# An LSTM and a state-space layer on one core: the convolution along time as matmuls with scaled weights, and seeds fetched 8 steps at a time

## The chip, the core and the metric

One core of one Trainium2 chip (trn2). The metric is device time in microseconds, the median of three runs: 2042.8 us before (2041.85 to 2042.94). Engines: PE (TensorE, matmul; PEld its weight loads), DVE (VectorE), ACT (ScalarE), POOL (GpSimd), SP (SyncE, which issues the DMAs here).

## The reference

Two layers run over 8 sequences of 512 steps and 512 features, each added to its input. The first is an LSTM whose start state is `cond`:

```python
a = xw_t + prev_h @ Wh            # xw = x @ Wx + b, 4 gates of 512
next_c = sigmoid(f) * prev_c + sigmoid(i) * tanh(g)
next_h = sigmoid(o) * tanh(next_c)
x = x + hs
```

The second takes that sum. Its convolution has 8 taps, and the weights of a tap are one row of `cond` (tap k, feature d: `cond[k, d]`):

```python
conv = conv_b + sum(x_pad[:, k:k + L, :] * conv_w[k, 0] for k in range(8))
proj = conv @ Wp + bp             # 128 columns
B_t, C_t = softplus(proj[..., :64]), tanh(proj[..., 64:])
u = x @ Ws + bs
state = decay * state + dt * B_t * u_t    # along time, 64 numbers a sequence
x = x + (C_t * state) @ Wo + bo
```

Everything is float32 at the entry and the exit.

## The kernel before

**The recurrence.** The loop over t runs 512 steps. In step t PE (`recur`, L403 to 418) multiplies the hidden state, split into an fp16 high and a low part (`hb`), by `Wh`, split in the same way (`whi`, `wlo`), into two PSUM banks, `recA` and `recB`: eight groups of eight matmuls, four of which stand on different column strips and run at the same time, so that the trace shows them as `x4`. The banks are not cleared: ACT has written into them beforehand the step's projected input, the *seed* (`seeds`, L547). DVE transposes a bank (`open_`, L701), adds high and low (L707), ACT takes the tanh of all gates (L624), DVE makes the cell (L712, L717), ACT its tanh (L634), POOL the new hidden state in float32 (L371), DVE its high part (L723) and its low part (L729). The low part releases PE for step t + 1. The two halves of the features (q = 0, 1) are interleaved. Every four steps DVE adds the hidden states to `yt` (`output`, L738).

**Work beside it.** After its part of step t each engine runs `beside(t)`, in program order, so that what is late in it delays the step after. The steps in which a job stands are written out by lists (`conv_when`, `post_when`, `u_when`, `bc_when`, `out_when`). Blocks are TB = 32 steps, groups are TT = 16:

- the projection of x for the next group on PE: four transposes (L382, "X" in the prediction) in steps 1 to 4 of a group, then 52 matmuls of 512 columns in four tiles of 12 (L400, "P") and one for the bias (L397, "B"). A planner hands the 52 to the first 13 steps of a group: `load_of` counts what else PE has in a step, two units for each listed job, and the lowest level at which all 52 fit gives each step its number (L254 to 276). ACT evacuates each tile (`x_rows`, L536), SP writes it to a scratch tensor (`rows_out`) and reads it back in the order of the steps (`rows_back`), four DMAs a tile, into one of two slots of `seed`. ACT evacuates the transposes (L529, L533), and DVE takes the low part of x (`x_low`, L675) in steps 6 and 7 of a group.
- the convolution of a finished block on DVE: 32 calls, one for each tap and each 128 features, over 256 columns (8 sequences x 32 steps), two a step in steps 1 to 16 after the block (`conv`, L748 to 764), into `cv`. The first tap of each is a `tensor_scalar` (L761), the others multiply and add to `cv` (L764).
- the projection of `cv` by `wp` on PE, four matmuls into the bank `pbc` (`y_bc`, L434 to 441); u = x @ Ws in four more (`y_u`).
- from step 19 after the block, two jobs a step (`post`): on ACT the evacuation of u, |p|, max(p, 0), sigmoid and tanh; on DVE the rest of the softplus (reciprocal in four parts, a series of seven terms, L771 to 793), the drive (L800), eight scans along time, one for a sequence (L809), and C times state (L818).
- the output of a block in two halves: transposes of `yt` (L448) and two matmuls by `woa` (L455) into the bank `po`, ACT's copy (L601) and SP's store (L352).

The last block is cut into two pieces of 16 steps, and for it and the block before it the jobs are denser (`MANY`), since nothing but the end waits behind them. The last piece's convolution is done in two parts, so that only part of it lies behind the last step.

A fp32 matmul call (L439, L455) shows in the trace as two PE instructions, so as `x2`.

**SP** runs one queue: for each t the load of x, the tiles' stores and their reading back, the outputs, each with its waits. `rows_back` waits (for its first tile) until the slot that it writes has been read to the end, `rows_out` until ACT has written the tile.

## Time and profile before

| | us |
|---|---|
| median of 3 runs (lowest, highest) | 2042.8 (2041.85, 2042.94) |
| the profiled execution's own time | 2045.69 |
| its span, first to last instruction | 2043.9 |
| from the start to the first transpose of the loop | 69.7 |
| PE busy (share of the span) | 1633.8 (80%) |
| DVE busy | 1616.9 (79%) |
| ACT busy | 1059.2 (52%) |
| POOL busy | 332.8 (16%) |
| mean granted share of TensorE's clock (2.4 GHz is 1) | 0.977 |

Busy time says little here: two engines are near 80%, and the steps form a ring in which each waits for the other. What counts is the time from one step to the next, read from the starts of the transposes of `recA` (L701, one each step), and the idle time ahead of each engine's part of the ring. The loop's first transposes start at 69.66 us, the last step's at 2022.61.

### The profile page before, as it was taken

The numbers are of one execution on the slowest core, as the hardware profiler recorded it, in microseconds if no ns is written. First come the engines' busy times: TensorE is split into PE (matmuls) and PEld (weight loads), VectorE is DVE, ScalarE is ACT, GpSimd is POOL, SyncE is SP. The second block draws the span as 40 slices with busy tenths as digits, with TensorE's granted clock in tenths as the row PEclk, the third lists the DMA queues.
The fourth block names the chain that finished last, engine by engine and source line by source line (L and its number), as shares of the span: only waits on it lengthen the run. The fifth ranks groups of instructions, "written<-read, shape, count | busy, mean of one in ns | idle before, by whom it ended". The sixth has DMA issues, their size and how long they took to land.

```text
span 2043.9 us, 88540 instructions
## 1 busy us (share of the span) xinstructions
PE 1633.8 (80%) x35298; PEld 1114.4 (55%) x35298; DVE 1616.9 (79%) x7457; ACT 1059.2 (52%) x4054; POOL 332.8 (16%) x1542
## 2 busy tenths in 40 slices
PE   4677888888788888878888887888878788887765
PEld 2455555555555555555555555555555555555543
DVE  8467878787887878888787887878788787878787
ACT  3455555555555555555555555555545555554432
POOL 0111111111111111111111111111111111111110
PEclk9899999999999999999999999999999999999976
DMA  5211111111111111111111111111111111111100
GB/s 186 73 35 45 42 49 49 41 44 46 40 59 48 49 39 40 48 44 60 44 49 44 34 49 49 58 41 49 39 44 49 49 54 41 47 39 39 49 13 12
DMA packets 111957, 98.55 MB, mean 48 GB/s; under 512 B 12097, under 2 KB 86389, under 8 KB 111030
## 3 DMA queue, kind: packets, MB, share of 16 engines
q1 hardware_dynamic: 111544, 92.89, 14.6%
q8 instruction: 278, 4.55, 1.0%
q14 instruction: 135, 1.11, 0.2%
HBM read 50.90 MB, written 41.94 MB: 45 GB/s over the span
## 4 chain that ended last, share of the span: by engine, by line
DVE 53%; ACT 19%; PE 16%; POOL 5%; issue 5%; DMA 0%; SPq 0%; DVEq 0%; POOLq 0%; ACTq 0%
DVE tr L701 19%; PE recA L413 11%; DVE pre L707 9%; DVE cvot L764 7%; ACT act L624 6%; POOL h L371 5%; ACT tc L634 5%; ACT recB L551 5%; DVE hb L729 4%; PE recB L413 3%; DVE prod L712 3%; ACT osc L630 2%; DVE acc L788 2%; DVE acc L775 1%; DVE yt L738 1%
## 5 line engine op out<-in xcount | busy, mean ns | idle before, releaser
L413 PE MATMUL recA<-whi,hb 128*16 128x256 f16 x8176 | 520.4, 276 | 353.7 <-DVE hb L729 350.9
L624 ACT ACTIVATE act<-pre 128x64 f32<-128x64 f32 x1024 | 262.8, 257 | 916.7 <-DVE pre L707 899.5
L413 PEld LDWEIGHTS recA<-whi,hb 128*16 128x16 f16 x8176 | 201.2, 88 | 609.6 <-DVE hb L729 555.3
L413 PE MATMUL recB<-wlo,hb 128*16 128x256 f16 x8176 | 520.8, 276 | 0.0
L413 PE MATMUL recB<-whi,hb 128*16 128x256 f16 x8176 | 520.8, 276 | 0.0
L413 PE MATMUL recA<-wlo,hb 128*16 128x256 f16 x8176 | 519.3, 276 | 0.0
L371 POOL TENSOR_TENSOR h<-osc,tc 128x16 f32<-128x16 f32 x1024 | 227.1, 222 | 504.9 <-ACT tc L634 504.9
L701 DVE STREAM_TRANSPOSE tr<-recA 128x256 f32<-128x256 f32 x512 | 227.7, 445 | 102.6 <-PE recA L413 98.5
L365 POOL TENSOR_SCALAR osc<-act 128x16 f32<-128x16 f32 x512 | 104.9, 205 | 1186.8 <-ACT act L624 1186.8
L712 DVE SCALAR_TENSOR_TENSOR prod<-act 128x32 f32<-128x32 f32 x1024 | 196.6, 192 | 121.7 <-ACT act L624 121.7
L723 DVE TENSOR_TENSOR hb<-osc,tc 128x16 f16<-128x16 f32 x1024 | 178.5, 174 | 84.3 <-ACT tc L634 82.6
L707 DVE TENSOR_TENSOR pre<-tr 128x64 f32<-128x64 f32 x1024 | 229.2, 224 | 17.6
L551 ACT ACTIVATE recA<-seed,mask 128x256 f32<-128x256 f32 x512 | 236.1, 461 | 10.6 <-DMA seed<-xw_rows 10.6
L729 DVE TENSOR_TENSOR hb<-h,hb 128x16 f16<-128x16 f32 x1024 | 179.8, 176 | 72.4 <-POOL h L371 6.4
L551 ACT ACTIVATE recB<-seed,mask 128x256 f32<-128x256 f32 x512 | 235.7, 460 | 0.0
L701 DVE STREAM_TRANSPOSE tr<-recB 128x256 f32<-128x256 f32 x512 | 229.1, 447 | 5.3 <-PE recB L413 5.2
L400 PE MATMUL pw<-wxh,xh 128*128 128x512 f32 x512 | 225.8, 441 | 9.1 <-DVE wxl L687 9.1
L400 PE MATMUL pw<-wxl,xh 128*128 128x512 f32 x512 | 219.8, 429 | 0.0
L413 PEld LDWEIGHTS recB<-wlo,hb 128*16 128x16 f16 x8176 | 206.8, 91 | 21.5
L413 PEld LDWEIGHTS recB<-whi,hb 128*16 128x16 f16 x8176 | 206.7, 91 | 21.4
L400 PE MATMUL pw<-wxh,xl 128*128 128x512 f32 x512 | 217.9, 426 | 0.0
L413 PEld LDWEIGHTS recA<-wlo,hb 128*16 128x16 f16 x8176 | 203.4, 89 | 11.5
(117 smaller groups left out, 1920.4 us busy)
## 6 DMA issues: line engine op xcount, KB each, us to landing
xw_rows<-xs SPq DMA_DIRECT2D x128, 256.0 KB, 2.2
seed<-xw_rows SPq DMA_DIRECT2D x512, 64.0 KB, 2.8
xn<-in_x_dram SPq DMA_DIRECT2D x32, 256.0 KB
out_dram<-cvot SPq DMA_DIRECT2D x32, 256.0 KB, 2.9
seed<-in_L_cond_Wh_dram SPq DMA_DIRECT2D x4, 1024.0 KB, 10.0
yt<-in_L_cond_Wx_dram SPq DMA_DIRECT2D x8, 256.0 KB, 5.4
cvot<-in_L_cond_Wx_dram SPq DMA_DIRECT2D x8, 256.0 KB, 4.1
wp<-in_L_cond_Wp_dram SPq DMA_DIRECT2D x1, 256.0 KB
```

Of the source, the lines that this page charges most:

```text
L365: pool.tensor_scalar(osc[0][:, :], act[0][:, 2, :], 1.0, SC, ALU.add, ALU.mult).then_inc(s_os[0], 1)
L371: pool.tensor_tensor(h32[:, 2 * q:2 * q + 2, t % HS, :], osc[q][:, :].rearrange("p (c b) -> p c b", c=2), tc[q][:, :].rearrange("p (c b) - ...
L400: pe.matmul(pw[c % 2][:, :], xx[:, g % 2, k, :], wxm[w][:, k, c, :, :, :], start=(k == 0 and part == 0), stop=False)
L413: ins = pe.matmul(rec[half][32 * j:32 * j + 2 * NB, 0:256].rearrange("p (c f) -> p c f", c=2), h[:, k, :], w[:, k, :, :].rearrange("p (c j ...
L551: act_eng.activation(rec[q][:, 0:256], seed[:, t // TT % 2, t % TT // 2, q, :], ACT.Copy, scale=mask[:, t % 2:t % 2 + 1]).then_inc(s_seed[ ...
L624: act_eng.activation(act[q][:, 0:G, :].rearrange("p g n -> p (g n)"), pre[q][:, :, :, :].rearrange("p g c b -> p (g c b)"), ACT.Tanh, scal ...
L701: dve.transpose(tr[q][:, :, :, :, :].rearrange("p c g z b -> p (c g z b)"), rec[q][:, 0:256]).then_inc(s_tr[q], 1)
L707: dve.tensor_tensor(pre[q][:, :, :, :].rearrange("p g c b -> p c g b"), tr[q][:, :, :, 0, :], tr[q][:, :, :, 1, :], ALU.add).then_inc(s_ad ...
L712: dve.scalar_tensor_tensor(prod[q][:, :, :], act[q][:, 0:2, :], 1.0, act[q][:, 3:5, :], ALU.add, ALU.mult).then_inc(s_prod[q], 1)
L723: dve.tensor_tensor(hb[t % 2][:, 2 * q:2 * q + 2, 0:NB], osc[q][:, :].rearrange("p (c b) -> p c b", c=2), tc[q][:, :].rearrange("p (c b) - ...
L729: dve.tensor_tensor(hb[t % 2][:, 2 * q:2 * q + 2, NB:2 * NB], h32[:, 2 * q:2 * q + 2, t % HS, :], hb[t % 2][:, 2 * q:2 * q + 2, 0:NB], ALU ...
L764: dve.scalar_tensor_tensor(cvv, src, cond_col(k, c), cvv, ALU.mult, ALU.add).then_inc(s_conv, 1)
```

## The change

The taps are moved into the weights. 32 DVE instructions, once, make `wpk[k, c] = wp[c] * cond[k, c]` (`scaled`, two a step in steps 14 to 29). The convolution and its projection are then 32 fp32 matmuls of PE for each block, each with its own weights and its own shifted window of `yt`, summed in the bank `pbc` (`conv` under the tensor engine). `cv` and `y_bc` go. The convolution's bias goes through `wp` once (`conv_bias`, step 24, four calls of one column) and is added to the bias columns `smT` and `smC` (`bias_sum`).

For blocks 0 to 11 the 32 calls stand at two a step in steps 5 to 10 after the block and one a step in steps 11 to 30, and `post` begins at step 31 instead of 19, the outputs at 48 instead of 36. For blocks 12 and 13 it is two a step from step 5, `post` from 21. The block 14 and the two last pieces have 3 a step, 5 a step, and 8 a step from step 508, with 16 narrow calls behind the last step. The planner counts two units for each call.

`wpk` takes 16 KB of each partition. `seed` is halved for it: its two slots hold 8 steps (TS) instead of 16, `rows_back` reads half a group at a time, and the second half is read when the first step of the group stands in SP's program. The staging of `Wh`, which lay in `seed`, lies in `seed` and `wpk`. The number of DMAs back doubles, from 16 to 32 a group, each half as large.

```diff
+    TS = 8
...
-        seed = sb("seed", [128, 2, TT // 2, 2, 256])
+        seed = sb("seed", [128, 2, TS // 2, 2, 256])
...
+        wpk = sb("wpk", [128, TAPS, KC, 2 * N])
...
-        wst = seed[:, :, :, :, :].rearrange("p s t q f -> p (s t q f)").rearrange("p (k n) -> p k n", k=KC)
+        wst = [seed[:, k, :, :, :].rearrange("p t q f -> p (t q f)") if k < 2 else
+               wpk[:, 4 * k - 8:4 * k - 4, :, :].rearrange("p z c n -> p (z c n)") for k in range(KC)]
...
-        MANY = (5, 7, 12)
+        MANY = (4, 6, 12)
...
+        def conv_order(i):
+            if i < NP - 1:
+                return [(c, k, a, e) for k in range(TAPS) for c in range(KC)]
+            reach = [min(e, e - HS + TAPS - 1 - k) for k in range(TAPS)]
+            return ([(c, k, a, reach[k]) for k in range(TAPS) for c in range(KC)] +
+                    [(c, k, reach[k], e) for k in range(TAPS) for c in range(KC) if reach[k] < e])
...
+        WPK = (14, 2)
+        CB = 24
+
+        conv_when, post_when, u_when, out_when = {}, {}, {}, {}
+        begin = T - TB + 1
         for i, (n, a, e) in enumerate(pieces):
+            jobs = len(conv_order(i))
             if i < LAST:
                 base = TB * n + TB
-                conv_when[i] = [(0, KC * TAPS, base + 1, 2)]
+                slow = i < LAST - 2
+                conv_when[i] = [(0, 12, base + 5, 2), (12, jobs, base + 11, 1)] if slow else [(0, jobs, base + 5, 2)]
                 u_when[i] = [base + 10 + k for k in range(KC)]
-                bc_when[i] = [base + z for z in (14, 15, 17, 18)]
-                post_when[i] = (base + 19, 2)
-                out_when[n, 0] = (base + 36, base + 37, base + 38)
-                out_when[n, 1] = (base + 39, base + 41, base + 42)
+                slot = base + (31 if slow else 21)
+                post_when[i] = (slot, 2)
+                out_when[n, 0] = (slot + 17, slot + 18, slot + 19)
+                out_when[n, 1] = (slot + 20, slot + 22, slot + 23)
                 continue
             many = MANY[i - LAST]
             slot = max(begin + 1, TB * n + e)
-            jobs = len(conv_order(i))
-            conv_when[i] = []
-            rest = 0
             if i == NP - 1:
-                slot = max(begin + 1, T - 2 * HS)
-                conv_when[i].append((0, KC * TAPS, slot, EARLY))
-                slot = max(slot + KC * TAPS // 8, T - HS)
-                conv_when[i].append((KC * TAPS, 3 * KC * TAPS // 2, slot, EARLY))
-                slot = max(slot + 2, T)
-                rest = 3 * KC * TAPS // 2
-            u_when[i] = [slot + 1] * KC
-            conv_when[i].append((rest, jobs, slot, many))
-            slot += (jobs - rest - 1) // many + 1
-            gap = (2, 1, 0)[i - LAST]
-            bc_when[i] = [slot + gap * k // 2 for k in range(KC)]
-            begin = slot + 3 * gap // 2 + 1
+                conv_when[i] = [(0, KC * TAPS, T - HS, EARLY), (KC * TAPS, jobs, T, jobs)]
+                u_when[i] = [T] * KC
+                slot = T + 1
+            else:
+                rate = (3, 5)[i - LAST]
+                conv_when[i] = [(0, jobs, slot, rate)]
+                u_when[i] = [slot + 1] * KC
+                slot += (jobs - 1) // rate + 1
+            begin = slot
             post_when[i] = (begin, many)
             slot = begin + (len(post_order(i)) - 1) // many + 2
...
-                    load_of[bc_when[i][k]] += 2
+            for lo, hi, first, rate in conv_when[i]:
+                for j in range(lo, hi):
+                    load_of[first + (j - lo) // rate] += 2
...
+                if c == 0 and g >= 2:
+                    for z in range(2):
+                        sync.wait_ge(s_seedin[z], 256 * (g - 1))
                 sync.dma_start(scratch[g % 2, c, :, :], xs[:, c, :]).then_inc(s_rows[c], 16)
 
-            def rows_back(g, c):
-
-                if c == 0 and g >= 2:
-                    sync.wait_ge(s_seed[1], TT * (g - 1))
-                if c == 0 and g == 0:
-                    sync.wait_ge(s_whi, KC)
-                    sync.wait_ge(s_wlo, KC)
+            def rows_back(g, c, z):
+
+                if c == 0:
+                    if 2 * g + z >= 2:
+                        sync.wait_ge(s_seed[1], TS * (2 * g + z - 1))
+                    elif z == 0:
+                        sync.wait_ge(s_whi, KC)
+                        sync.wait_ge(s_wlo, KC)
                 sync.wait_ge(s_rows[c], 16 * (g + 1))
                 back = scratch[g % 2, c, :, :].rearrange("(t q) (j f) -> j q t f", q=2 * NB, j=4)
                 for j in range(4):
-                    sync.dma_start(seed[32 * j:32 * j + 2 * NB, g % 2, :, c // 2, 128 * (c % 2):128 * (c % 2) + 128],
-                                   back[j]).then_inc(s_seedin, 16)
+                    sync.dma_start(seed[32 * j:32 * j + 2 * NB, z, :, c // 2, 128 * (c % 2):128 * (c % 2) + 128],
+                                   back[j, :, TS // 2 * z:TS // 2 * z + TS // 2, :]).then_inc(s_seedin[z], 16)
...
-                    rows_back(0, c - 1)
-            rows_back(0, KC - 1)
+                    rows_back(0, c - 1, 0)
+            rows_back(0, KC - 1, 0)
+            for c in range(KC):
+                rows_back(0, c, 1)
...
+                if t % TT == 0 and TT <= t < T:
+                    for c in range(KC):
+                        rows_back(t // TT, c, 1)
                 if t % TT == TT // 2 and 4 <= t // TT + 3 < NG:
                     load_x(t // TT + 3)
                 if t < T - TT:
                     for c in range(tiles_done(t - 1) if t % TT else 0, tiles_done(t)):
                         rows_out(t // TT + 1, c)
-                        rows_back(t // TT + 1, c)
+                        rows_back(t // TT + 1, c, 0)
...
-            def y_bc(i, k):
+            def conv_bias():
+
+                pe.wait_ge(s_late, 16 * 6)
+                pe.wait_ge(s_vecT, 1)
+                for c in range(KC):
+                    ins = pe.matmul(pbc[:, 0:1], wp[:, c, :], convb_col(c), start=(c == 0), stop=(c == KC - 1))
+                ins.then_inc(s_cbmm, 1)
+
+            def conv(i, j):
                 n, a, e, cols = span(i)
-                if k == 0 and i:
-                    pe.wait_ge(s_ct, i)
-                pe.wait_ge(s_conv, max(conv_count[i, k, p, TAPS - 1] for p in range(len(parts_of(i)))))
-                ins = pe.matmul(pbc[:, 0:cols], wp[:, k, :], cv[:, k, 0:cols], start=(k == 0), stop=(k == KC - 1))
-                if k == KC - 1:
+                order = conv_order(i)
+                c, k, lo, hi = order[j]
+                if j == 0:
+                    if i == 0:
+                        pe.wait_ge(s_cb, 2)
+                        pe.wait_ge(s_wpk, TAPS * KC)
+                    else:
+                        pe.wait_ge(s_ct, i)
+                    pe.wait_ge(s_halo, n + 1)
+                last = hi - 1 + k - (TAPS - 1)
+                if last >= 0:
+                    pe.wait_ge(s_yadd, (TB * n + last) // HS + 1)
+                ins = pe.matmul(pbc[:, NB * (lo - a):NB * (hi - a)], wpk[:, k, c, :],
+                                yt[:, n % XR, c, NB * (lo + k):NB * (hi + k)],
+                                start=(j == 0), stop=(j == len(order) - 1), skip_group_check=True)
+                if j == len(order) - 1:
                     ins.then_inc(s_bcmm, 1)
...
+                    for lo, hi, first, rate in conv_when[i]:
+                        for j in due(t, first, rate, hi - lo):
+                            conv(i, lo + j)
...
-                if t == TB:
-                    pe.wait_ge(s_late, 16 * 6)
+                if t == CB:
+                    conv_bias()
...
-                if t % TT == 0 and q == 0:
-                    act_eng.wait_ge(s_seedin, 256 * (t // TT + 1))
-                act_eng.activation(rec[q][:, 0:256], seed[:, t // TT % 2, t % TT // 2, q, :],
+                if t % TS == 0 and q == 0:
+                    act_eng.wait_ge(s_seedin[t // TS % 2], 256 * (t // TT + 1))
+                act_eng.activation(rec[q][:, 0:256], seed[:, t // TS % 2, t % TS // 2, q, :],
...
-            def conv(i, part, c, z):
-                n, a, e, cols = span(i)
-                lo, hi, taps = parts_of(i)[part]
-                k = taps[z]
-                cvv = cv[:, c, NB * (lo - a):NB * (hi - a)]
-                src = yt[:, n % XR, c, NB * (lo + k):NB * (hi + k)]
-                last = hi - 1 + k - (TAPS - 1)
-                if last >= 0 and (z == 0 or part):
-                    dve.wait_ge(s_yadd, (TB * n + last) // HS + 1)
-                if z == 0:
-                    dve.wait_ge(s_halo, n + 1)
-                    if i:
-                        dve.wait_ge(s_bcmm, i)
-                    dve.tensor_scalar(cvv, src, cond_col(k, c), convb_col(c), ALU.mult, ALU.add).then_inc(s_conv, 1)
-                else:
-                    dve.wait_ge(s_conv, conv_count[i, c, part, z - 1])
-                    dve.scalar_tensor_tensor(cvv, src, cond_col(k, c), cvv, ALU.mult, ALU.add).then_inc(s_conv, 1)
+            def scaled(j):
+
+                k, c = j // KC, j % KC
+                if j == 0:
+                    dve.wait_ge(s_late, 16 * 6)
+                dve.tensor_scalar(wpk[:, k, c, :], wp[:, c, :], cond_col(k, c), None, ALU.mult).then_inc(s_wpk, 1)
+
+            def bias_sum():
+                dve.wait_ge(s_cbmm, 1)
+                dve.tensor_tensor(smT[:, 0:1], smT[:, 0:1], pbc[0:N, 0:1], ALU.add).then_inc(s_cb, 1)
+                dve.tensor_tensor(smC[N:2 * N, 0:1], smC[N:2 * N, 0:1], pbc[N:2 * N, 0:1], ALU.add).then_inc(s_cb, 1)
...
+                for j in due(t, *WPK, TAPS * KC):
+                    scaled(j)
+                if t == CB + 1:
+                    bias_sum()
```

## Rows read from the trace of the kernel before

**Rows 1.** The page: the chain that ended last, share by line

```profile
DVE tr L701 19%; PE recA L413 11%; DVE pre L707 9%; DVE cvot L764 7%; ACT act L624 6%; POOL h L371 5%; ACT tc L634 5%; ACT recB L551 5%; DVE hb L729 4%; PE recB L413 3%; DVE prod L712 3%; ACT osc L630 2%; DVE acc L788 2%; DVE acc L775 1%; DVE yt L738 1%
```

**Rows 2.** Waits, whole span: who waited for whom, us in total, times, longest

```profile
PE recA L413 <- DVE hb L729: 350.9, 463, 3.8
```

**Rows 3.** Windows: start:end length, busy us (instructions) by engine, clock, DMA

```profile
core 0: us, PE busy (x) PEld busy (x) DVE busy (x) ACT busy (x) POOL busy (x), PEclk, DMA share, GB/s
310.34:1754.33 1443.99, 1200.17 (x26412) 819.89 (x26404) 1165.25 (x5462) 784.03 (x3024) 249.09 (x1152) 1.00 0.15 47
1874.20:1947.43 73.23, 56.96 (x1120) 38.69 (x1116) 58.31 (x255) 32.43 (x128) 10.37 (x48) 0.91 0.12 38
1947.43:2022.61 75.18, 48.39 (x1018) 32.16 (x1014) 60.54 (x292) 27.70 (x114) 9.70 (x45) 0.75 0.05 13
```

**Rows 4.** Timeline of PE, a step without side work: start us, us, instruction

```profile
904.03 0.28 PE L413 MATMUL recB<-wlo,hb 128*16 128x256 f16 x4
906.05 0.29 PE L413 MATMUL recA<-whi,hb 128*16 128x256 f16 x4 [1.74 <-DVE hb L729]
```

**Rows 5.** Timeline of PE, a step with seven entries beside

```profile
918.69 0.28 PE L413 MATMUL recB<-wlo,hb 128*16 128x256 f16 x4
918.90 0.33 PE L382 MATMUL px<-ident,xn 128*128 128x128 f32 x1
...
919.30 0.40 PE L400 MATMUL pw<-wxl,xh 128*128 128x512 f32 x1
919.63 0.50 PE L397 MATMUL pw<-bhl,ones 33*128 33x512 f32 x1
920.06 0.50 PE L400 MATMUL pw<-wxh,xh 128*128 128x512 f32 x1
...
920.96 0.29 PE L413 MATMUL recA<-whi,hb 128*16 128x256 f16 x4
```

**Rows 6.** Timeline of PE, a step with two fp32 calls and three P

```profile
1921.11 0.70 PE L439 MATMUL pbc<-cvot,wp 128*128 128x256 f32 x2
1921.64 0.60 PE L455 MATMUL po<-woa,ys 65*128 65x256 f32 x2
...
1922.31 0.40 PE L400 MATMUL pw<-wxh,xl 128*128 128x512 f32 x1
1922.55 0.40 PE L400 MATMUL pw<-wxl,xh 128*128 128x512 f32 x1
```

**Rows 7.** Timeline of DVE, the transposes of recA in steps 239 to 241, 246 to 248

```profile
967.61 0.45 DVE L701 STREAM_TRANSPOSE tr<-recA 128x256 f32<-128x256 f32 x1
...
971.43 0.45 DVE L701 STREAM_TRANSPOSE tr<-recA 128x256 f32<-128x256 f32 x1
...
975.08 0.45 DVE L701 STREAM_TRANSPOSE tr<-recA 128x256 f32<-128x256 f32 x1
...
993.49 0.45 DVE L701 STREAM_TRANSPOSE tr<-recA 128x256 f32<-128x256 f32 x1 [0.54 <-PE recA L413]
...
997.47 0.43 DVE L701 STREAM_TRANSPOSE tr<-recA 128x256 f32<-128x256 f32 x1
...
1001.63 0.43 DVE L701 STREAM_TRANSPOSE tr<-recA 128x256 f32<-128x256 f32 x1
```

**Rows 8.** Groups by line and shape: busy us, mean ns of one, idle before

```profile
L764 DVE SCALAR_TENSOR_TENSOR cvot<-yt,vecT,cvot 128x256 f32<-128x256 f32 x420 | 183.1, 479 | 0.4 <-issue 0.4
...
L439 PE MATMUL pbc<-cvot,wp 128*128 128x256 f32 x120 | 42.3, 434 | 0.0
```

**Rows 9.** Timeline: the last seeds' DMAs of a group, and their first use

```profile
1021.63 1.72 SPq L306 DMA_DIRECT2D seed<-xw_rows  x4
...
1028.30 0.46 ACT L551 ACTIVATE recA<-seed,mask 128x256 f32<-128x256 f32 x1
```

**Rows 10.** The seeds' DMAs (L306), whole span

```profile
DMA to landing us min/median/max: 2.1/2.8/4.3
```

**Rows 11.** Timeline of SP, ahead of the loop

```profile
65.10 1.32 SPq L289 DMA_DIRECT2D xn<-in_x_dram  x2
```

**Rows 12.** Timeline, behind the last step: u, and the last wp matmuls

```profile
2025.71 0.69 PE L429 MATMUL pu<-yt,ws 128*64 128x64 f32 x16 [2.50 <-DVE yt L738]
...
2029.04 1.22 PE L439 MATMUL pbc<-cvot,wp 128*128 128x128 f32 x4 [0.54 <-DVE cvot L764]
```

More of the change, by code:

```diff
@@ L108, in lstm_ssm_kernel @@
         s_rows = [sem(f"s_rows{c}") for c in range(KC)]
-        s_seedin = sem("s_seedin")
+        s_seedin = [sem(f"s_seedin{z}") for z in range(2)]
         s_out = [sem(f"s_out{i}") for i in range(2)]
@@ L171, in span @@
             return n, a, e, NB * (e - a)
-        def parts_of(i):
+        def conv_order(i):
             n, a, e, cols = span(i)
-            down = list(range(TAPS - 1, -1, -1))
-            return [(a, e, down)] if i < NP - 1 else [(a, e - 2 * HS, down), (e - 2 * HS, e, down[::-1])]
-        def conv_order(i):
-            groups = ((0, 1), (2, 3)) if i < LAST else (range(KC),)
-            order = [(part, c, z) for part in range(len(parts_of(i))) for cs in groups for z in range(TAPS) for c in cs]
-            if i == NP - 1:
-                late = [(1, c, z) for cs in ((0, 1), (2, 3)) for z in range(TAPS // 2, TAPS) for c in cs]
-                order[-len(late):] = late
-            return order
-        conv_count = {}
-        for i in range(NP):
-            for part, c, z in conv_order(i):
-                conv_count[i, c, part, z] = len(conv_count) + 1
+            if i < NP - 1:
[3 more added lines that the diff above has]
+                    [(c, k, reach[k], e) for k in range(TAPS) for c in range(KC) if reach[k] < e])
         def rcp_parts(key):
@@ L321, in _ @@
             for k in range(KC):
-                sync.dma_start(wst[:, k, :], whv[:, k, :]).then_inc(s_wh[k], 16)
+                sync.dma_start(wst[k], whv[:, k, :]).then_inc(s_wh[k], 16)
             for c in range(KC):
@@ L464, in beside @@
                             y_u(i, k)
-                    for k in range(KC):
-                        if bc_when[i][k] == t:
-                            y_bc(i, k)
+                    for lo, hi, first, rate in conv_when[i]:
+                        for j in due(t, first, rate, hi - lo):
+                            conv(i, lo + j)
                 for n in range(NBLK):
@@ L844, in beside @@
                 for i in range(NP):
-                    order = conv_order(i)
-                    for lo, hi, first, rate in conv_when[i]:
-                        for j in due(t, first, rate, hi - lo):
-                            conv(i, *order[lo + j])
                     order = post_order(i)
@@ L906, in _ @@
                 dve.wait_ge(s_wh[k], 16)
-                dve.tensor_reduce(top[:, k:k + 1], wst[:, k, :], mybir.AxisListType.X, ALU.max,
+                dve.tensor_reduce(top[:, k:k + 1], wst[k], mybir.AxisListType.X, ALU.max,
                                   apply_absolute_value=True).then_inc(s_max, 1)
```

11 lines of the change are left out of this document (4 added, 7 removed).

## The prediction

> **What bounds the kernel now.** I read the chain of waits first [rows 1]: lines of VectorE (DVE) lead it, and the convolution's, L764, is 7% of the span, so it looks as if 7% could go. The list of waits corrects that [rows 2]: in 463 of 511 steps TensorE (PE) sits idle until the hidden state's last piece arrives (DVE, L729), 351 us in all, some 0.7 us a step. Each of the 512 steps is a ring PE - DVE - ScalarE (ACT) - GpSimd - DVE - PE, and both PE and DVE hang side work ("beside") on it. Side work costs only what sticks out of the gap that the ring leaves, so I worked out the two gaps.
>
> *The floor.* With nothing on PE beside the recurrence the step is 3.65 us; the gap on PE from the last recB group to the next recA is 906.05 - 904.03 = 2.02 us [rows 4].
>
> *DVE's gap.* Transposes of one bank 971.43 to 975.08 are 3.65 apart with two convolution calls in between: hidden. 967.61 to 971.43 is 3.82, with the same pair and the addition to yt (L738). 993.49 to 997.47 is 3.98, with two reciprocals and one subtraction of xl; 997.47 to 1001.63 is 4.16, with these and L738 [rows 7]. A call's mean is 0.479 [rows 8], and the next instruction starts about 0.08 before its recorded end, so a call counts 0.395; L738 counts 0.20, xl 0.33, a reciprocal 0.41, a term of the series 0.39. All four steps then fit one rule: what DVE's list has beyond about 0.81 us is added to the step.
>
> *PE's gap.* In the step of [rows 5] the list is one transpose (X), two projections (P), the bias matmul (B), three P. From the last recB to the first entry 0.21; X with the first P 0.40; P to B 0.33; B 0.43; from the next P to recA 0.90 = 0.34 + 0.235 + 0.33. So P is 0.235 (1922.31 to 1922.55, [rows 6]), the first P or the first P after B 0.34, a P that ends the list 0.33, and B costs 0.63 extra inside the list, 0.52 at its end. The gap there was 920.96 - 918.69 = 2.27, 0.25 over, with no idle: the rule sees overruns already. For a convolution call on PE the wp matmul is the same shape [rows 8]: 0.53 for the first of a step (1921.11 to 1921.64), 0.43 for one behind another fp32 call (1921.64 to 1922.31 is 0.67, a call and one P of 0.235) [rows 6]. Three P behind two such calls end at 1.99 of 2.02.
>
> In steps 64 to 447 a block of 32 steps lasts 1443.99/12 = 120.3 [rows 3] against 32 x 3.65 = 116.8. So all that side work costs a block now is 3.5 us; by the two rules it is 3.3, nearly all DVE's (steps 1, 2, 3, 6, 7, 11, 15, 22, 23 and 27 of the block). The last 31 steps last 73.23 + 75.18 = 148.4 against 113.2, so 35 us lie there [rows 3].
>
> **The change part by part, per block.** DVE loses 32 calls (28 x 0.395 + 4 x 0.33 = 12.4 us), but most of that lay in the gap. What stays is the softplus and scan, at steps 31 to 46 after the block instead of 19 to 34. New meetings: two terms with xl at step 6 (0.78 + 0.33, 0.30 over), these with L738 at step 7 (0.50 over), 0.05 at step 9; two reciprocals with L738 at step 3 (0.20), hidden under PE below. DVE's cost falls from 3.1 to 0.85.
>
> PE gains 32 calls in place of 4. The planner counts each as two projections and refills the slots: its level is 7 units where it was 5 and 6. Its new lists, each set against 2.02:
> - steps 1 and 3, X 6P B: 0.21 + 0.40 + 5 x 0.235 + 0.09 + 0.43 = 2.31, over 0.29 each; step 4, X 7P: over 0.10;
> - step 7, two calls, B, P: 0.23, but DVE's delay in step 6 gives PE that time: 0;
> - steps 8 and 9, two calls and 3P, and steps 21, 22, 24, 25, 27, one call with 5P or with an output matmul and 3P: 1.97 to 2.02, nothing over and nothing left;
> - steps 12 and 17 to 19: 0.09 to 0.10 each, 0.38;
> - step 20, call X P B 3P, 0.52; steps 23 and 26, call, 4P and B inside, 0.39 each; step 28, B last, 0.20.
> Sum 2.6. After: 2.6 + 0.85 = 3.45 where it was 3.3. **In the steady state DVE's overruns are traded for PE's, to +0.2 a block, +2.6 for 13 blocks (steps 64 to 479).** Block 1 (steps 32 to 63) has no softplus beside it yet: 2.6 by the rules before, 1.7 after, -0.9. The price of a call is the delicate term: with 0.43 replaced by 0.48 my lists lengthen by 9 us in all, with 0.53 by 24.
>
> Hidden or small. The 32 scalings of wp, two a step in steps 14 to 29: bounded by nothing and by L764's 0.479 a piece, I take 0.25, as their half width is nearest to a half call; 0.5 a step lies in DVE's 0.81, which holds no convolution in that block; 0.25 in all. The bias column: eight one-column PE instructions once, at step 24, 0 to 8 x 0.27; I take 0.3. Their uncovered cost would be 8 and 2. The waits of PE on the tanh of the block before, on the halo and on yt are met four steps earlier. Two more on DVE, for late weights and for the bias column, are met by their step as well; behind them the transposes would queue.
>
> Seeds in halves: the first half's last tile leaves in the same step as before. Its four DMAs are issued from 1021.63 to 1023.35 and its use begins at 1028.30 [rows 9]; with the longest landing, 4.3 [rows 10], counted from the last issue, about 1.1 is left. PE's later B takes 0.2 of it. SyncE (SP) now blocks on the free half until step 6 of a group; behind that stand tiles, an x load and stores that are due later. Sixteen more issues a group, at about 0.43 each, are 7 us of SP's 58. I take 0; without the cover a group pays what it lacks.
> Start: the first seeds are half as large, gain 0 to 1; the x load that was issued at 65.10 [rows 11] moves behind 16 more issues, to about 72, and PE needs its data some 10 us after 65.10, in the loop's second step: loss 0 to 2. I take +0.5.
>
> **The tail.** Before, DVE has five to eight calls a step and the dense softplus there: by its rule 8.1 over in steps 480 to 485, 4.1 in 489 to 495, 5.7 in 496 to 500, 10.8 in 503 to 509, 28.7 in all. 35.3 were seen; the other 6.6 I lay to the clock, 0.91 and 0.75 of 2.4 GHz in these two stretches where the middle has 1.00 [rows 3]. After, steps 480 to 492 are PE's: 9 and 10 P, then three calls with up to 4P (0.63 over, 2.04 with the u matmuls), together 9.8 over; steps 494 to 499 DVE's softplus and scan, 3.1; 503 to 507 DVE's, 3.1; 508 to 510 eight half-width calls a step with the output matmuls, 1.6. Sum 17.6, gain 11.1. The idle stretches shrink, so of the 6.6 I give back 2 (bounds: a loss of 3, if halved clock falls on the calls, and a gain of 6.6).
> The Trainium skill, "TensorE: Matmul & The Clock Gate", Part 1, says that the gate's default is the throttled state and that activity releases it; [rows 3] agree, the clock falls where PE's busy share does. By that rule convolutions on PE keep the tail at 2.4 GHz.
> Behind the last step: from 2025.71, when L738 lets the u matmuls go, to the end of the last wp matmul, 2030.26, are 4.6 us [rows 12]. After: the u matmuls' 0.7 and 16 calls of 8 to 32 columns, between nothing and 0.43 each; I take 0.24, half of the wide one, 3.9, so 0 (bounds -3.9 and +3).
>
> **Sum.** Start +0.5, block 0 +0.5, block 1 -0.9, steady +2.6, tail -11.1, clock -2, end 0: -10.4. The profiled execution took 2045.7 (span 2043.9); 2035.3 after. The median of the runs shown is 2042.8, 2.9 lower: **2032.4**.
>
> **Rivals.**
> A, slower: a call does not run at 0.43 behind another but at 0.53, as the first of a step does, because every call brings other weights and another slice of yt. Place: PE's lists of steps 5 to 28. 24 us more than the sum: 2057; it turns the sign from 0.48 on. For it: only few rows have two fp32 calls in a row. Against: the two calls of [rows 6] have different weights.
> B, no change: PE's lists meet other waits (ACT's evacuations, DVE's lists) that the two rules leave out, 0.5 to 0.8 a block more. 13 blocks eat the tail's gain: 2041. For it: blocks now cost 0.2 more than the rules say. Against: the rules hit the single steps.
> C, much faster: B and the long lists overrun less, say by 2 of 2.6 a block, 26 us: 2006. Against: [rows 5].
> D, the rule on the clock: the tail at 2.4 GHz throughout, 4.6 beyond the sum: 2028. Against: steps 493 to 495 and 503 to 507 still leave PE without side work.
>
> **Chances.** Forecast 0.59, D 0.09, C 0.07, B 0.12, A 0.13. About 4 us (0.2%) is what a measurement can tell from none: faster 0.75, same 0.12, slower 0.13. Range 2017 to 2046: it takes in D, B, and the terms' bounds (end 4, clock 5, start 2, 0.6 a block), and leaves out most of A and C. The forecast's own range is 2024 to 2038.
>
> **What would show it.** Right: blocks of the middle still about 120.3, the list of waits with PE's idle at L729 well below 351 us and steps 20, 23, 26 the long ones; steps 480 to 511 near 135; L764 gone from the chain and PE lines in its place. Wrong: a call behind a call at 0.5 or more; middle blocks under 119 (C) or over 121 (A); an ACT wait on seeds in the loop.

## The result, and the profile after

The changed kernel takes 2035.85 us (median of 8 runs, 2034.13 to 2037.28) where the kernel before, run beside it, takes 2042.27 (8 runs, 2040.4 to 2045.78): a ratio of 0.9968, 95% interval 0.9957 to 0.9978. The profiled execution took 2036.82 us, its span is 2035.0 and its mean granted clock 0.988 (0.977 before). The span is 8.9 us shorter than the one shown of before, the median 6.4: the profiled execution of before lies 3.4 us above its kernel's median, the one of after 1.0.

The chain that ended last, share by line, which answers to [rows 1]:

```profile
PE recA L416 22%; PE recB L416 12%; DVE tr L723 11%; PE pw L403 11%; PE pbc L459 7%; DVE pre L729 5%; ACT act L646 4%; POOL h L374 3%; DVE hb L751 2%; ACT tc L656 2%; PE pw L400 2%; DVE prod L734 2%; DVE acc L804 2%; ACT recB L573 1%; PE po L477 1%
```

The waits that answer to [rows 2] and to the seeds' question: who waited for whom, us in total, times, longest.

```profile
DVE tr L723 <- PE recA L416: 273.2, 380, 14.8
PE recA L416 <- DVE hb L751: 156.2, 194, 2.7
...
ACT recA L573 <- DMA seed<-xw_rows: 8.2, 1, 8.2
```

The convolution's line on DVE, 7% of the chain, is gone; its calls on PE (L459) are 7% too. PE leads the chain with what was DVE's share. PE's idle time ahead of recA has fallen from 351 us in 463 steps to 156 in 194, and DVE now waits for PE instead (273 us in 380 steps, 98.5 us in 137 before). ACT waits for a seed once, ahead of the loop.

The stretches of [rows 3] in the new kernel: steps 64 to 447, 480 to 495, 496 to 510 (from one start of recA's transposes to another).

```profile
core 0: us, PE busy (x) PEld busy (x) DVE busy (x) ACT busy (x) POOL busy (x), PEclk, DMA share, GB/s
313.02:1759.55 1446.53, 1343.46 (x27097) 953.15 (x27085) 1038.17 (x5094) 790.42 (x3027) 249.95 (x1152) 1.00 0.15 47
1880.97:1950.49 69.52, 64.05 (x1168) 48.30 (x1168) 42.82 (x214) 32.61 (x128) 10.41 (x48) 0.99 0.14 41
1950.49:2013.22 62.73, 50.29 (x1116) 39.27 (x1109) 46.86 (x227) 28.02 (x114) 9.74 (x45) 0.96 0.05 14
```

The twelve middle blocks took 1443.99 us and take 1446.53, with 143 us more PE work in them and 127 us less of DVE's. The tail took 73.23 and 75.18 and takes 69.52 and 62.73, and its clock is 0.99 and 0.96 where it was 0.91 and 0.75.

Laid out over the whole span (in us, from the same starts of transposes), beside the terms of the prediction:

| stretch | before | after | difference | predicted |
|---|---|---|---|---|
| start to the loop's first transposes | 69.66 | 66.86 | -2.8 | +0.5 (with the x load's loss) |
| block 0, steps 0 to 31 | 120.40 | 127.80 | +7.4 | +0.5 |
| block 1 | 120.27 | 118.37 | -1.9 | -0.9 |
| steps 64 to 479 | 1563.86 | 1567.94 | +4.1 | +2.6 |
| steps 480 to 510 | 148.41 | 132.25 | -16.2 | -11.1 - 2 |
| step 511 to the end | 21.3 | 21.8 | +0.5 | 0 |
| sum | 2043.9 | 2035.0 | -8.9 | -10.4 |

One row is far out of line: block 0. Its step 1 took 9.51 us, where it took 3.65 before. The timeline of SP ahead of the loop (start us, us, instruction), which answers to [rows 11]:

```profile
56.49 12.63 SPq L304 DMA_DIRECT2D seed<-xw_rows  x24
69.16 0.43 SPq L333 DMA_DIRECT2D wp<-in_L_cond_Wp_dram  x1
...
72.45 1.32 SPq L283 DMA_DIRECT2D xn<-in_x_dram  x2
```

And PE's timeline in step 1, in the same columns, with the idle time ahead of an instruction and what ended it:

```profile
71.99 0.28 PE L416 MATMUL recB<-wlo,hb 128*16 128x256 f16 x4
76.70 0.47 PE L385 MATMUL px<-ident,xn 128*128 128x128 f32 x1 [4.42 <-DMA xn<-in_x_dram]
76.83 0.78 PE L403 MATMUL pw<-wxh,xh 128*128 128x512 f32 x1
77.40 0.63 PE L403 MATMUL pw<-wxh,xl 128*128 128x512 f32 x1
77.83 0.63 PE L403 MATMUL pw<-wxl,xh 128*128 128x512 f32 x1
```

The x load of group 2 leaves SP at 72.45, behind 24 seed loads and six late ones; PE's first transpose of x wants it at 72.3 and stands in PE's one queue, so everything behind it waits for 4.42 us, the next recurrence included. The projections after it start 0.43 to 0.57 us apart, where 0.235 was usual: from 76.70 us to the end of the step, behind the idle stretch, the granted clock is 0.50, so PE comes back at the lower of its two levels, 1.2 GHz.

### The profile page after: what moved, and what is told of

It is laid out like the page before. It is cut to its first block, busy times and chain, and to the rows that moved or that the text cites. A ratio compares the mean times of both kernels' runs of the same rounds, so it can differ in the third digit from the quotient of the medians.

```text
span 2035.0 us, 90458 instructions
## 1 busy us (share of the span) xinstructions
PE 1818.0 (89%) x36290; PEld 1293.2 (64%) x36290; DVE 1434.9 (71%) x6915; ACT 1065.5 (52%) x4054; POOL 333.9 (16%) x1542
## 4 chain that ended last, share of the span: by engine, by line
PE 57%; DVE 27%; ACT 8%; issue 3%; POOL 3%; SPq 1%; DMA 0%; DVEq 0%
PE recA L416 22%; PE recB L416 12%; DVE tr L723 11%; PE pw L403 11%; PE pbc L459 7%; DVE pre L729 5%; ACT act L646 4%; POOL h L374 3%; DVE hb L751 2%; ACT tc L656 2%; PE pw L400 2%; DVE prod L734 2%; DVE acc L804 2%; ACT recB L573 1%; PE po L477 1%
## 5 line engine op out<-in xcount | busy, mean ns | idle before, releaser
L416 PE MATMUL recB<-whi,hb 128*16 128x256 f16 x8176 | 514.6, 274 | 0.0
L416 PE MATMUL recB<-wlo,hb 128*16 128x256 f16 x8176 | 514.5, 274 | 0.0
L459 PE MATMUL pbc<-yt,wpk 128*128 128x256 f32 (+5 forms) x1120 | 323.9, 399 | 0.0
L403 PE MATMUL pw<-wxh,xh 128*128 128x512 f32 x512 | 235.0, 459 | 8.8 <-DVE wxl L709 8.8
L459 PEld LDWEIGHTS pbc<-yt,wpk 128*128 128x128 f32 x1120 | 172.7, 190 | 83.8 <-issue 77.2
L403 PE MATMUL pw<-wxh,xl 128*128 128x512 f32 x512 | 222.5, 435 | 0.0
```

Source lines behind the costliest of these rows:

```text
L403: pe.matmul(pw[c % 2][:, :], xx[:, g % 2, k, :], wxm[w][:, k, c, :, :, :], start=(k == 0 and part == 0), stop=False)
L416: ins = pe.matmul(rec[half][32 * j:32 * j + 2 * NB, 0:256].rearrange("p (c f) -> p c f", c=2), h[:, k, :], w[:, k, :, :].rearrange("p (c j ...
L459: ins = pe.matmul(pbc[:, NB * (lo - a):NB * (hi - a)], wpk[:, k, c, :], yt[:, n % XR, c, NB * (lo + k):NB * (hi + k)], start=(j == 0), sto ...
```

## The experiments

My theory after reading the two traces: the two rules of the prediction (what DVE's list has beyond about 0.81 us is added to the step; what PE's list has beyond 2.02 us is added to the step) hold for the calls as priced; the block 0 row is the order of loads on SP and nothing of the convolution; the tail's gain above the sum is the clock. The rivals stand in the expectations below.

**1. The x loads first** (kernel: the changed one).

```diff
             rows_back(0, KC - 1, 0)
+            load_x(2)
+            load_x(3)
             for c in range(KC):
                 rows_back(0, c, 1)
...
-            load_x(2)
-            load_x(3)
             for t in range(END):
```

> The changed kernel, with the x loads of groups 2 and 3 issued on SP ahead of the 16 second-half seed loads and the six late weight loads. Theory (the mis-sized start term): in the changed kernel step 1 takes 9.51 us where a free step takes 3.65, because PE's first x transpose stands in its list and waits for an x load that SP issued only at 72.45 us, behind 24 seed loads; with the load issued first step 1 falls back to about 3.65, and the stretch at half clock that follows the stop goes with it. That is 5.9 us for step 1 and up to 1.5 more for the clock: 2028.5 to 2030.5 us against 2035.9. Rival (the stop only moves: the transposes would then wait for something else of the start, or the later second halves of the seeds stop ScalarE before step 8): a gain under 1 us, 2035 or more, with step 1 or step 8 long.

Measured: 2028.32 us against 2040.59 of before beside it, ratio 0.9936 (0.9923 to 0.9950). By the ratios that is 0.32%, 6.5 us, below the changed kernel, within the 5.4 to 7.4 expected; the rival falls. Step 1 is 3.65 us, block 0 119.59. SP's and PE's timelines of this kernel:

```profile
56.62 3.71 SPq L304 DMA_DIRECT2D seed<-xw_rows  x8
60.38 1.32 SPq L283 DMA_DIRECT2D xn<-in_x_dram  x2
61.74 8.36 SPq L304 DMA_DIRECT2D seed<-xw_rows  x16
```

```profile
72.50 0.33 PE L385 MATMUL px<-ident,xn 128*128 128x128 f32 x1
```

The load leaves at 60.38, 12 us earlier, and the transpose has nothing to wait for; nothing waits for the 16 loads issued after it. The order was the whole cause of the stop in step 1.

**2. The seeds alone** (kernel: before, with the seeds' buffer, the loads and their order on SP as in the change).

```diff
+    TS = 8
-        seed = sb("seed", [128, 2, TT // 2, 2, 256])
+        seed = sb("seed", [128, 2, TS // 2, 2, 256])
...
+            for c in range(KC):
+                rows_back(0, c, 1)
             sync.dma_start(wp[:, :, :], Wp.rearrange("(k p) n -> p k n", p=128)).then_inc(s_late, 16)
```

> The kernel before with only the seeds changed (8 steps at a time, two halves, the same order on SP; the convolution stays on VectorE). Theory: the new stop at step 1 belongs to the order of the loads alone, so this kernel starts its loop about 2.8 us earlier and loses 5.9 us at step 1 and up to 1.5 to the clock: 2.5 to 4.5 us slower than before, 2045 to 2047 us; the loop behind block 0 is unchanged, and no seed is waited for. Rival 1 (the stop comes from the scaled weights or the calls that PE has new in block 0): about 2.8 us faster than before, 2039.5. Rival 2 (loads of half the size cost something in every block): over 6 us slower, spread over the blocks.

Measured: 2046.74 us against 2040.59, ratio 1.0032 (1.0020 to 1.0043), 4 to 9 us slower than before, 6.5 in the middle. The sign is the theory's; the 2.5 to 4.5 it gave is too low, as step 1 lost more: without any convolution on PE it is 11.02 us, with a wait of 5.95 for xn. Rival 1 falls by the sign. Rival 2 falls by the place, as the blocks last as long as before (those of steps 64 and 96 120.05 and 120.32, before 120.06 and 120.31).

**3. The seeds alone, the x loads first** (both edits above, on the kernel before).

> The kernel before with the seeds change alone, as in the run of the seeds alone, but with the x loads of groups 2 and 3 issued ahead of the second-half seed loads. Theory (the halved seeds are worth the earlier start of the loop, 2.8 us in the traces, and nothing in the loop; the loss was only the order on SP): 2 to 3.5 us faster than before, and some 7 to 9 us faster than the kernel with the seeds alone, with step 1 back at 3.65 us. What is then left between this kernel and the changed one with the x loads first, 9 to 10 us, is the convolution's. Rival (the halves cost something in the loop that the early start only hides): no faster than before, with the blocks of the middle above 120.3 us.

Measured: 2038.97 us against 2040.87, ratio 0.9992 (0.9983 to 1.0000). That is 0 to 3.5 us faster, 1.6 in the middle: the sign as the theory said, though the interval reaches no change, and the size a little under it. Step 1 is 3.65, and steps 64 to 447 take 1442.59 where the kernel before takes 1443.99, so the halves cost nothing in the loop, and the rival falls. Against the run of the seeds alone it is 0.40%, 8 us. What lies between this ratio and that of experiment 1 is the convolution with the lists that go with it: 0.9992 to 0.9936, 11.4 us, more than the 9 to 10 that I expected. So the change is three things: the halved seeds about -2, the convolution about -11, and the new order of the loads +6.5 to +8.

**4. PE kept busy in the old tail** (kernel: before).

```diff
+        FILL_FROM, FILL_MANY, FILL_SKIP = 493, 5, (501, 502)
...
+            def filler(t):
+                if FILL_FROM <= t < T and t not in FILL_SKIP:
+                    for z in range(FILL_MANY):
+                        pe.matmul(px[:, :], xh[:, 0, 0, :], wxm[0][:, 0, 0, :, :, :], start=True, stop=True)
...
             def beside(t):
+                filler(t)
```

> The kernel before with five extra matmuls a step (128x256, into the px bank, whose content nobody reads by then) in PE's list in steps 493 to 511 but 501 and 502, where the list is already 1.28 us long. They change no result and wait for nothing. Theory (clock): the kernel before ran about 4.4 us longer than the two rules of the prediction say in steps 493 to 511, at a granted clock of 0.75; PE kept busy there keeps the high level, and the stretch gives back 3 to 4.4 us: 2038 to 2039.5 us, with the granted clock of 1948 to 2023 us above 0.9. Rival (the excess is VectorE's own long lists, not the clock): no gain, 2042 or a little more, whether the clock rises or not.

Measured: 2037.64 us against 2040.59, ratio 0.9980 (0.9971 to 0.9989): 4.1 us faster by the ratio, 2.9 by the medians, with more work on PE. The windows of steps 493 to 510 and their columns as above, first of the kernel before, then of this one:

```profile
1933.04:2022.61 89.57, 55.34 (x1186) 36.87 (x1190) 72.82 (x345) 32.59 (x135) 11.64 (x54) 0.75 0.05 14
```

```profile
1932.99:2019.03 86.04, 62.65 (x1267) 44.49 (x1268) 72.07 (x346) 32.59 (x135) 11.62 (x54) 0.98 0.06 15
```

DVE's work is the same (72.8 and 72.1 us), the granted clock goes from 0.75 to 0.98, and the stretch is 3.5 us shorter: of its 89.57 us this much was the clock's. The rules alone give 85.2 for it (18 x 3.65, and 19.5 over), so 0.8 is left. The size is that of two single executions. The kernels of experiments 2 and 3 run the same lists as the kernel before in these steps, and in their executions the clock there was 0.86 and 0.84:

```profile
1935.16:2022.99 87.83, 50.53 (x1184) 34.82 (x1188) 72.36 (x346) 32.59 (x135) 11.69 (x54) 0.86 0.07 19
```

```profile
1925.54:2014.34 88.80, 53.22 (x1184) 35.97 (x1188) 72.47 (x346) 32.59 (x135) 11.68 (x54) 0.84 0.07 19
```

Against these the filler's stretch is 1.8 and 2.8 us shorter; the whole-kernel gain is 2 to 6 us by its interval. The rival falls: VectorE's lists were left as they were, and the time fell with the clock's rise. The Trainium skill, "TensorE: Matmul & The Clock Gate", Part 1, says that the low level is the default and that activity lifts it; the filler's run agrees, as nothing but PE's own activity was changed.

**5. The calls of twelve blocks left out** (kernel: the changed one; 360 of the 384 calls of these blocks are gone, and with them those taps from its result).

```diff
                 order = conv_order(i)
                 c, k, lo, hi = order[j]
+                if i < LAST - 2 and 0 < j < len(order) - 1:
+                    return
```

> The changed kernel with the convolution calls of blocks 0 to 11 left out but the first and the last of each (360 of 384; those taps of the convolution are missing from the result), everything else of its plan kept: projections, transposes and output matmuls stay in their steps. Theory (a call costs the step only where it makes PE's list longer than 2.02 us): by the same two rules the middle blocks fall from 120.2 to 118.3 us, 21.5 us over steps 32 to 416: 2013 to 2016 us against 2035.9, although PE is rid of 360 times 0.43 us = 155 us of work. Steps 1, 3, 20, 23, 26 of a block keep no call and stay as long as they are but for 20, which falls from 4.16 to 3.67; steps 17 to 19 keep their 3.74. Rival 1 (the calls also cost where they fit, by weight loads or the semaphore waits they carry): a gain of 40 us or more. Rival 2 (the lists' excess in the middle blocks is VectorE's alone): under 5 us.

Measured: 2016.18 us against 2043.42, ratio 0.9867 (0.9852 to 0.9882): 20.6 us below the changed kernel by the ratios, and steps 32 to 415 take 1423.65 where they took 1444.23, also 20.6. Expected were 21.5. Steps 64 to 447:

```profile
312.32:1739.10 1426.78, 1194.73 (x26437) 828.04 (x26425) 1038.03 (x5093) 786.18 (x3027) 247.95 (x1152) 1.00 0.16 47
```

PE has 149 us less work than in the changed kernel's row above and the stretch is 19.8 us shorter: seven eighths of the calls' time lay in the gap and cost nothing. Both rivals fall. Of the single steps I had named, 20 fell to 3.68 (3.67 was said), and 1, 3, 4, 6 and 7 kept their 3.94, 3.89, 3.75, 3.95 and 4.13. But steps 17 to 19, 23 and 26, of which I had written that they would keep their length, fell to 3.65 too. I had overlooked there that their lists held a call; the total was worked out from the lists and had it.

**6. The same side work of PE, placed by its prices** (kernel: the one with the x loads first).

```diff
-                conv_when[i] = [(0, 12, base + 5, 2), (12, jobs, base + 11, 1)] if slow else [(0, jobs, base + 5, 2)]
-                u_when[i] = [base + 10 + k for k in range(KC)]
+                conv_when[i] = ([(sum(CONV[:z]), sum(CONV[:z + 1]), base + z, CONV[z]) for z in range(TB) if CONV[z]]
+                                if slow else [(0, jobs, base + 5, 2)])
+                u_when[i] = [base + 14 + k // 2 for k in range(KC)] if slow else [base + 10 + k for k in range(KC)]
...
+            if TB <= TT * g < TB * (LAST - 1):
+                room = ROOM[g % 2]
```

CONV is the number of calls in each step of a block, (0, 0, 0, 0, 0, 2, 2, 1, 1, 1, 1, 3, 1, 3, 2, 1, 1, 0, 1, 0, 1, 1, 0, 1, 1, 2, 1, 0, 0, 2, 3, 0), ROOM the number of projection matmuls in each slot, and the output matmuls stand six to eight steps later.

> The kernel of the x loads issued first, with PE's side work of blocks 1 to 12 placed anew: the same calls, projections, transposes and output matmuls, but their counts per step chosen by their measured durations (a convolution call 0.43 us behind another, 0.53 first; a projection matmul 0.235) so that no list exceeds the room of 2.02 us; the convolution of a block runs in uneven counts over steps 5 to 30 of the next block, the output matmuls stand 6 steps later. Theory (rule of the prediction: what a PE list has over 2.02 us is added to the step, and nothing else of the calls costs time): the middle blocks fall from 120.2 to 117.8 us each, 27.6 us over steps 32 to 416: 2001 to 2004 us, if the kernel with only the x loads first is at 2029 to 2031. PE's idle time that the low part of h ends (it was 156 us) grows, and the transposes' wait for PE (273 us in 380) falls below 150 occurrences over 0.1 us. Rival (the calls cost the step by something other than the length of the list, or VectorE's lists then end the steps instead): a gain under 10 us, 2020 or more, with the steps 227, 230, 231 and others longer than before.

Measured: 2001.41 us against 2040.59, ratio 0.9808 (0.9795 to 0.9822). Steps 32 to 415 take 1417.03 where the kernel with the x loads first takes 1444.11: 27.1 us of the 27.6 foretold, with not one instruction less on PE. Steps 64 to 447, and two of the waits:

```profile
305.75:1726.61 1420.86, 1340.73 (x27097) 945.76 (x27085) 1035.93 (x5094) 787.22 (x3027) 248.06 (x1152) 1.00 0.16 47
```

```profile
DVE tr L731 <- PE recA L424: 243.9, 380, 14.8
PE recA L424 <- DVE hb L759: 129.8, 236, 2.7
```

The block of steps 224 to 255 has five steps over 3.69 us left (2, 3, 6, 7 and 24) where the changed kernel has fifteen. What I had foretold of the waits is wrong: PE's idle time fell (158 us in the kernel with the x loads first, 130 here, in 236 steps instead of 196) instead of growing, as lists that were too long gave their work to lists that had room; and DVE still waits for PE in 380 steps, since in a step at the floor it does too.

**7. DVE's jobs and the tail placed the same way** (kernel: that of experiment 6). DVE's softplus, scan and gate jobs of a block get counts per step, 2, 2, 3, 2, 1, 2, 2, 1, 0, 2, 2, 2, 1, 4, 4, 1; block 12 is planned like those before it; the jobs of steps 448 to 511 stand in lists.

```diff
-                slow = i < LAST - 2
+                slow = i < LAST - 1
...
-                post_when[i] = (slot, 2)
+                post_when[i] = listed(slot, RATE if slow else (2,) * 15 + (1,))
...
+                conv_when[i] = listed(*CALLS[i])
+                u_when[i] = list(((480, 480, 492, 492), (496, 499, 502, 503))[i - LAST])
+                post_when[i] = listed(*POST[i])
```

> The kernel with PE's side work placed anew, and three further changes of the plan: VectorE's softplus, scan and gate jobs of a block in uneven counts over 16 steps, chosen by their measured durations so that a list stays under about 0.8 us; block 12 treated like the blocks before it; and the last 32 steps' calls, projections, output matmuls and jobs placed by a search over the same two rules, with the output of the last block's first half moved behind step 511. No arithmetic changes. Theory (the two rules): blocks 2 to 11 fall by another 1.07 us each, block 12 by 3.65, steps 448 to 480 by 3.35, steps 480 to 511 by 10.0, in all 28.7 us below the kernel with PE's work placed anew: 1971 to 1977 us. Rival 1 (the clock: PE has less to do in steps 495 to 507 and falls to its low level there, as in the kernel before): 4 to 6 us of the tail's gain lost, 1976 to 1980. Rival 2 (VectorE's lists under 0.8 us are not free either): the middle blocks stay near 118.3 us and the gain is under 18 us, 1983 or more.

Measured: 1973.28 us against 2043.42, ratio 0.9661 (0.9648 to 0.9674), 3.4% below the kernel before and the best of all. Steps 64 to 447 and 480 to 510:

```profile
302.29:1710.30 1408.01, 1341.10 (x27082) 944.47 (x27074) 1033.73 (x5076) 786.09 (x3024) 249.81 (x1152) 1.00 0.16 48
1828.13:1890.74 62.61, 60.88 (x1153) 45.91 (x1153) 40.21 (x207) 31.37 (x126) 10.41 (x48) 1.00 0.11 36
1890.74:1949.67 58.93, 49.55 (x1130) 38.83 (x1122) 48.78 (x233) 28.91 (x116) 9.75 (x45) 1.00 0.10 25
```

The middle blocks are 117.3 us, 0.5 above the floor of 116.8. Against experiment 6, steps 32 to 415 lose 9.4 us (11.8 foretold), steps 416 to 447, which block 12's jobs load, 3.5 (3.65), the block after them 3.5 (3.35) and the tail 12.2 (10.0), with the clock at 1.00: both rivals fall. PE and DVE do the work that they did in the changed kernel, in 63 us less.

## Why the prediction came out as it did

The forecast was 2032.4 with a range of 2017 to 2046; the time is 2035.85, and faster, as it said. The total came this near, 3.5 us, because misses of both signs offset each other, which is luck. By its own steps:

**The gap rules.** Right. The twelve blocks of steps 64 to 447 grew by 2.5 us in all, 0.21 each, where +0.2 was said. The single steps came out as listed but for one: in the block of steps 224 to 255, step 20 with 0.52 over was to be 4.17 and is 4.18; 23 and 26 with 0.39, 4.04, are 4.04 and 4.05; 28 with 0.20, 3.85, is 3.84; 6 and 7 with 0.30 and 0.50 of DVE's are 3.96 and 4.13. Step 24, for which nothing was to be over, is 3.99 (last section). The transposes of recA at both ends of steps 20, 23 and 24 answer to [rows 7]:

```profile
990.79 0.45 DVE L723 STREAM_TRANSPOSE tr<-recA 128x256 f32<-128x256 f32 x1 [0.63 <-PE recA L416]
994.97 0.45 DVE L723 STREAM_TRANSPOSE tr<-recA 128x256 f32<-128x256 f32 x1 [1.25 <-PE recA L416]
...
1002.26 0.45 DVE L723 STREAM_TRANSPOSE tr<-recA 128x256 f32<-128x256 f32 x1 [0.40 <-PE recA L416]
1006.30 0.45 DVE L723 STREAM_TRANSPOSE tr<-recA 128x256 f32<-128x256 f32 x1 [0.59 <-PE recA L416]
1010.29 0.45 DVE L723 STREAM_TRANSPOSE tr<-recA 128x256 f32<-128x256 f32 x1 [0.72 <-PE recA L416]
```

The prices behind the rules stand in PE's timeline of step 20, which answers to [rows 5]:

```profile
991.11 0.28 PE L416 MATMUL recB<-wlo,hb 128*16 128x256 f16 x4
991.33 0.70 PE L459 MATMUL pbc<-yt,wpk 128*128 128x256 f32 x2
991.86 0.27 PE L385 MATMUL px<-ident,xn 128*128 128x128 f32 x1
...
992.31 0.50 PE L400 MATMUL pw<-bhl,ones 33*128 33x512 f32 x1
992.75 0.50 PE L403 MATMUL pw<-wxh,xh 128*128 128x512 f32 x1
...
993.65 0.29 PE L416 MATMUL recA<-whi,hb 128*16 128x256 f16 x4
```

From 991.11 to 993.65 are 2.54 us, 0.52 over 2.02; the call takes 0.53 to the next entry (991.33 to 991.86), B 0.44. And a call behind another, the price that rival A disputed, in PE's timeline in step 230, whose list is two calls (four instructions) and three projections:

```profile
939.11 1.13 PE L459 MATMUL pbc<-yt,wpk 128*128 128x256 f32 x4
939.89 0.59 PE L403 MATMUL pw<-wxh,xh 128*128 128x512 f32 x1
940.32 0.40 PE L403 MATMUL pw<-wxh,xl 128*128 128x512 f32 x1
```

The two calls and one projection that follows them take 940.32 - 939.11 = 1.21 = 0.53 + 0.43 + 0.235 + 0.01; at 0.53 each they would take 1.30. Rival A (0.53 each) and rival C (long lists cost less) are refuted by these rows and by experiments 5 and 6, rival B (other waits eat the gain) by the blocks' 0.21.

Off within the steady term is one block: steps 448 to 479, which I counted like the others, went from 119.87 to 121.42. Its lists hold six to eight projections a step at the start and the whole convolution in 16 steps. That is 1.55 of the 4.1 measured. Block 1 gained 1.9 where 0.9 was said: its 118.37 is what the rules give for after (116.8 and 1.7) to 0.1, and the 120.27 of before is 0.9 more than they gave.

**The start.** This is the step that failed. It said that the x load issued at 65.10 "moves behind 16 more issues, to about 72, and PE needs its data some 10 us after 65.10, in the loop's second step: loss 0 to 2. I take +0.5." The issue came at 72.45, as said. But the need was set at "some 10 us after 65.10", a time that belongs to the old loop; the loop itself began 2.8 us earlier, as the halved first seeds were worth 2.8 and not 0 to 1. So the transposes were due at 72.3, the load was 4.4 late, and step 1 lost 5.86: the stop, and projections at half clock behind it. Start and block 0 together came to +4.6 where +1.0 was said; the other 1.5 of block 0 lies mostly in steps 13 to 17 (21.4 us, before 20.1), and there in the clock (below). Experiments 1 to 3 show the order as the cause, with 6.5 to 8 us; why the halved seeds let the loop start 2.8 us earlier, no run takes apart.

**The tail and its clock.** The rules' 11.1 stand: they give 130.8 us for steps 480 to 510 after, and 132.25 were measured. Beyond them lies the clock: of the 6.6 us laid to it I gave back 2, and between these two executions 5.1 came back. Part of that is the one execution of before: its 148.41 is a long one, as the same lists took 146.87 and 145.89 in experiments 2 and 3, while those of after took 133.10, 132.37 and 133.77 in experiments 1, 5 and 6. From mean to mean (147.06 and 132.87) the tail gains 14.2, so about 3 of the clock's 6.6 came back, one more than I gave. The clock is 0.99 and 0.96 there, with PE busy 92% and 80% of the two stretches where it was 78% and 64%, which is rival D's mechanism; it had 0.09, and its 4.6 us beyond the sum came in part only. Experiment 4 shows in the kernel before that activity on PE alone raises the clock, and what that returns. The objection to D, that steps 493 to 495 and 503 to 507 leave PE without side work, was right on the lists and cost no more than the 1.5 to 3 us that lie above the rules' 130.8. The sign named for this, the tail's 31 steps near 135, was missed by 3 us on the good side.

**The small terms.** The seeds in halves cost the loop nothing: the wait for seeds occurs once, at the start, and landing (L304), which answers to [rows 10], is

```profile
DMA to landing us min/median/max: 1.7/1.8/3.9
```

1.8 us in the middle and 3.9 at most, where loads of double the size took 2.8 and 4.3. The end: u and the late calls, which answer to [rows 12],

```profile
2016.46 0.69 PE L432 MATMUL pu<-yt,ws 128*64 128x64 f32 x16 [0.69 <-DVE yt L760]
2017.07 4.28 PE L459 MATMUL pbc<-yt,wpk 128*128 128x8 f32 x32
```

take 4.9 us where 4.6 was said.

## What to carry to other kernels

In a ring of engines, price each engine's side work by the gap the ring leaves it and compare list by list: moving 32 calls a block from one full engine to another was worth nothing in the middle here, while spreading the same calls by measured prices was worth 27 us, and the same for DVE and the tail 28 more. A load that is moved behind others in a queue is to be set against the time at which it will be needed in the new kernel, with everything else that the change moves earlier. PE's queue was one line here: a transpose of 0.47 us that waited for a load held up the recurrence behind it for 4.42 us.

## What I had not expected

PE's clock in block 0 is not the same from one execution to the next. Steps 13 to 15 hold the same instruction lists in the changed kernel and in that with the x loads first; step 14 took 5.30 us at a granted clock of 0.50 in the first and 3.66 at 1.00 in the second, after steps in which PE had little beside the recurrence:

```profile
126.00:131.30 5.30, 3.58 (x72) 2.23 (x68) 3.14 (x17) 1.63 (x7) 0.65 (x3) 0.50 0.10 26
```

```profile
120.20:123.86 3.66, 1.94 (x76) 1.44 (x68) 3.02 (x18) 1.63 (x7) 0.65 (x3) 1.00 0.07 19
```

The kernel before had 4.57 in this step and that of experiment 6 5.31. So 1.5 us or so of a single profile's block 0 can be this and not the change, and the tail's clock above differs in the same way.

Step 248 (step 24 of its block) takes 3.99 us in the changed kernel and in those of experiments 1, 5, 6 and 7, whatever stands in its lists, with DVE's low part of h starting 0.3 us late behind GpSimd; in experiment 7's kernel so:

```profile
979.69 0.22 POOL L388 TENSOR_TENSOR h<-osc,tc 128x16 f32<-128x16 f32 x1 [0.42 <-ACT tc L671]
980.29 0.18 DVE L766 TENSOR_TENSOR hb<-h,hb 128x16 f16<-128x16 f32 x1 [0.47 <-POOL h L388]
```

It isn't alone. In experiment 7's kernel 18 of the steps 64 to 447 take 3.91 to 3.99 us, and in each of them DVE's high or low part of h starts about 0.32 us later in the step than elsewhere. Together they are 5.7 of the 6.6 us that these 384 steps lie above 3.65 each, so the lists cost next to nothing there. Of the 18, 17 have in the trace an 8 KB packet on the DMA queue that loads instructions (q14), where only 96 of all 384 have one. That points to the loading of DVE's program; no run here tests it, and the cause is left open.
